# kv of a linear attention as (KP' H) Wv: G products of one PSUM bank between the K products

**Profiler page.** The page is one execution under the profiler, slowest core; times in us unless marked ns, Lnnn a source line. Parts: engine busy times, 40 slices in busy tenths (PEclk is TensorE's granted clock), DMA queues, the critical chain, the costliest instruction groups (busy, mean ns, idle before and its releaser), DMA issues.

```text
span 1700.8 us, 25401 instructions; the slowest of 8 cores (1693.3 to 1700.8 us)
## 1 busy us (share of the span) xinstructions
PE 1641.5 (97%) x8060; PEld 762.8 (45%) x8060; DVE 1015.8 (60%) x1439; ACT 935.4 (55%) x1620; POOL 326.0 (19%) x220
## 2 busy tenths in 40 slices
PE   3899999999999899999999999999999999999986
PEld 2445444444444344444444444444444444444432
DVE  4644443334325857657676576765768558685683
ACT  4545433333324566657566576665756657566553
POOL 1333343333342110120101201012010120101000
PEclk9999999999999999999999999999999999999998
DMA  9888679688633213452424524245242452423312
GB/s 272 227 240 146 148 141 132 139 114 147 130 50 56 33 26 69 92 130 50 123 54 109 130 50 124 56 106 131 50 121 56 110 129 52 118 52 110 100 26 99
DMA packets 123442, 180.74 MB, mean 106 GB/s; under 512 B 81072, under 2 KB 81072, under 8 KB 123312
## 3 DMA queue, kind: packets, MB, share of 16 engines
q1 hardware_dynamic: 110688, 138.75, 31.4%
q0 software_dynamic: 12624, 40.38, 16.5%
HBM read 168.58 MB, written 33.59 MB: 119 GB/s over the span
## 4 chain that ended last, share of the span: by engine, by line
PE 92%; DVE 2%; ACT 2%; issue 2%; DMA 1%; DVEq 0%; SPq 0%; ACTq 0%
PE PS L238 63%; PE PS L476 12%; PE PS L342 12%; PE PS L269 2%; PE PS L349 2%; DMA RST<-wkT 1%; DVE RV L789 1%; ACT junk L1012 1%; DVE RV L780 0%; ACT junk L998 0%; DVE RYF L738 0%; PE PS L227 0%; DVE RYF L573 0%; ACT junk L902 0%; PE PS L411 0%
## 5 line engine op out<-in xcount | busy, mean ns | idle before, releaser
L476 PE MATMUL PS<-RV,RST 128*128 128x512 bf16 x1024 | 244.8, 383 | 8.8 <-DVE RV L780 8.1
L573 DVE SCALAR_TENSOR_TENSOR RYF<-PS,rstd,RKB 128x1024 bf16<-128x1024 f32 x64 | 82.1, 1284 | 265.3 <-PE PS L238 260.7
L238 PE MATMUL PS<-RW,RT 128*128 128x512 bf16 x1024 | 235.5, 384 | 2.1 <-DVE RYF L573 1.6
L238 PE MATMUL PS<-RV,RT 128*128 128x512 bf16 x1024 | 231.7, 379 | 1.8 <-DVE RV L547 1.8
L238 PE MATMUL PS<-RWO,RT 128*128 128x512 bf16 x1008 | 225.5, 385 | 0.0
L238 PE MATMUL PS<-RWC,RW 128*128 128x512 bf16 x1024 | 223.8, 379 | 0.7 <-DVE RYF L738 0.7
L922 ACT ACTIVATE RYF<-PS,rstd 128x1024 bf16<-128x1024 f32 x64 | 71.3, 1114 | 277.1 <-PE PS L238 268.1
L238 PE MATMUL PS<-RST,RV 128*128 128x512 bf16 x1024 | 223.6, 379 | 0.0
L342 PE MATMUL PS<-RT,RWQ 128*128 128x512 bf16 x960 | 210.8, 379 | 0.0
L707 DVE TENSOR_TENSOR RYF<-PS,boB 128x1024 f32<-128x1024 f32 x64 | 78.4, 1225 | 218.6 <-PE PS L238 216.8
L1135 POOL TENSOR_TENSOR RKA<-RKA,RYF 128x1024 f32<-128x1024 f32 x64 | 141.8, 2216 | 299.1 <-DVE RYF L581 279.0
(11 more groups left out here) (115 smaller groups left out, 1911.7 us busy)
## 6 DMA issues: line engine op xcount, KB each, us to landing
RX<-x SPq DMA_DIRECT2D x128, 512.0 KB, 9.8
out<-RYF SPq DMA_DIRECT2D x64, 512.0 KB, 8.1
RT<-xt POOLq DMA_DIRECT2D x62, 512.0 KB, 8.7
RST<-wkT SPq DMA_DIRECT2D x8, 512.0 KB, 16.9
RST<-wvT SPq DMA_DIRECT2D x8, 512.0 KB, 17.2
RST<-wqT SPq DMA_DIRECT2D x8, 512.0 KB, 14.5
RST<-wo SPq DMA_DIRECT2D x8, 512.0 KB, 12.9
rB<-rsd SPq DMA_DIRECT2D x16, 256.0 KB, 6.3
```

The lines of the kernel that those rows point to most:

```text
L238: ins = pe.matmul(p[:, half * 512:(half + 1) * 512], lhs(kd), rhs(kd, half), start=(kd == 0), stop=(kd == NCH - 1))
L476: ins = pe.matmul(bank(b), WF[:, kd, c * 128:(c + 1) * 128], xk[:, kd, :], start=(kd == 0), stop=(kd == NCH - 1))
L573: v.scalar_tensor_tensor(KP[:, u % KPR, :], pair(pair_no("K", u)), rstd[:, u:u + 1], bkB[:, :], OP.mult, OP.add).then_inc(sem["kst"], 1)
```

**Starting point.**

| | before |
|---|---|
| time, median of 3 runs | 1712.43 us (1711.94 to 1712.80) |
| profiled execution: its span on the slowest core | 1700.8 us |
| spans of the 8 cores | 1693.3 to 1700.8 us |
| TensorE busy | 1641.5 us, 97% |
| VectorE, ScalarE, GpSimd busy | 1015.8, 935.4, 326.0 us |
| share of TensorE in the chain that ended last | 92% |
| TensorE busy in 40 to 60 and in 60 to 80 us | 14.74 and 18.16 of 20 us |
| the 64 fold matmuls of Wv | 5.2 us of TensorE |
| addition of 1,024 columns of PSUM on VectorE | 1,224 ns |

**Reference program.**

```python
# per core: x is [8192, 1024]; 16 heads of 64; LN is layernorm without gain
h   = LN(x)
q, k, v = h @ Wq + bq, h @ Wk + bk, h @ Wv + bv
qp  = relu(q @ rw) + EPS                 # per head
kp  = relu(k @ rw) + EPS                 # per head, [8192, 64]
kv  = kp.T @ v                           # per head, summed over all rows
out = (qp @ kv) / (qp @ kp.sum(rows) + EPS)
x   = x + LN(out @ Wo + bo)
g   = LN(x); gp = g moved down by one row
xr, xk = mix(g, gp, mu_r), mix(g, gp, mu_k)
x   = x + LN(sigmoid(xr @ W_r) * (relu(xk @ W_k)**2 @ W_v))
```

**Modification.** V is not computed any more. ScalarE writes the normalised rows H in bf16 (h_make), and TensorE multiplies them with kp: G = H' kp, all 1,024 by 1,024 of it, in 128 products of eight matmuls each. A product takes one bank: the rows go in 8 groups of 8 tiles, each group twice, once for either half of kp's 512-column features, and in each of the 16 stages eight K products alternate with eight G products of the stage before. VectorE adds each G product into a float32 accumulator, which lies where the staging region was. kv is then Wv' G, for the diagonal blocks alone: 64 matmuls of 128 columns (8 blocks by 8 parts of the sum) at the end of the pass, with an unfolded Wv that is loaded in the last K stage. Mean and variance of x come from bn_stats and bn_aggr on VectorE. Eight banks are taken in turn in place of three pairs. Wq and Wo are staged through one tile buffer, and W_k, W_r and W_v of the feed-forward part are loaded after the accumulators are free.

```diff
-            def v_a(u):
...
-            def kv_a(u):
...
+            def k_a(k):
+
+                s, t = k // 8, k % 8
+                p = take("K", k)
+                j, i = 2 * (s // 2) + t // 4, t % 4
+                if i == 0:
                     pe.wait_ge(sem["xt%d" % (j % 3)], 32 * (j // 3 + 1))
...
+                sl = slice(512 * (s % 2), 512 * (s % 2) + 512)
+                for kd in range(NCH):
+                    ins = pe.matmul(p, XT[j % 3][:, kd, i * 128:(i + 1) * 128],
+                                    WP[:, kd, sl],
+                                    start=(kd == 0), stop=(kd == NCH - 1))
+                ins.then_inc(sem["pk"], 1)
+
+            def g_a(q):
+
+                s, d = q // 8, q % 8
+                p = take("G", q)
+                sl = slice(512 * (s % 2), 512 * (s % 2) + 512)
+                for t in range(GS):
+                    if d == 0:
+                        pe.wait_ge(sem["hm"], GS * (s // 2) + t + 1)
+                        pe.wait_ge(sem["kmx"], KIN[8 * s + t] + 1)
+                    ins = pe.matmul(p, H[s // 2 % 2][:, t,
+                                                     d * 128:(d + 1) * 128],
+                                    KP[:, t, sl],
+                                    start=(t == 0), stop=(t == GS - 1))
+                ins.then_inc(sem["pG"], 1)
+
+            def kv_a(h, d):
+
+                pe.wait_ge(sem["gac"], 8 * (NS - 2 + h) + d + 1)
+                if d == 0:
+                    pe.wait_ge(sem["wal"], 64)
+                    pe.wait_ge(*done(6 + h))
+                for c in range(4 * h, 4 * h + 4):
+                    sl = slice(c * 128, (c + 1) * 128)
+                    ins = pe.matmul(kvP[:, sl], WA[:, d, sl], GT[:, d, sl],
+                                    start=(d == 0 and c % 4 == 0),
+                                    stop=(d == NCH - 1),
                                     skip_group_check=True)
...
+            for k in (0, 1, 2, 3, 8, 9, 10, 11, 4, 5, 6, 7):
+                k_a(k)
+            for s in range(1, NS + 1):
+                for t in range(8):
+                    if k_of(s, t) is not None:
+                        k_a(k_of(s, t))
+                    g_a(8 * (s - 1) + t)
+                    if folded(s, t) is not None:
+                        fold(folded(s, t))
+                    if s == 6 and t == 0:
+                        b2_a()
...
+                    if s == NS:
+                        kv_a(0, t)
+                        if t >= 2:
+                            kv_a(1, t - 2)
...
+            def x_stat(u):
+
+                if u >= NU:
+                    return
+                v.wait_ge(*xload(u))
+                if u >= 4:
+                    v.wait_ge(sem["mvs"], u - 3)
+                for h in range(2):
+                    v.bn_stats(bst[:, u % 4, h, :],
+                               xslot(u)[:, 512 * h:512 * h + 512]
+                               ).then_inc(sem["bst"], 1)
...
+            def k_out(k):
+                s, t = k // 8, k % 8
+                u, h = GS * (s // 2) + t, s % 2
+                sl = slice(512 * h, 512 * h + 512)
+                v.wait_ge(sem["pk"], KIN[k] + 1)
...
+                if KIN[k] == 0:
+                    v.wait_ge(sem["b1e"], 2)
+                if s >= 2:
+                    v.wait_ge(sem["pG"], 8 * (s - 1))
+                    v.wait_ge(sem["kacc"], KIN[k - 16] + 1)
+                v.scalar_tensor_tensor(KP[:, t, sl], bank(bank_no("K", k)),
+                                       rstd[:, u:u + 1], bkB[:, sl],
                                        OP.mult, OP.add
...
+            def g_out(q):
+
+                s, d = q // 8, q % 8
+                v.wait_ge(sem["pG"], q + 1)
+                p = bank(bank_no("G", q))
+                a = acc[:, s % 2, d, :]
+                if s < 2:
+                    v.tensor_copy(a, p).then_inc(sem["gac"], 1)
+                    return
+                v.wait_ge(sem["gac"], q - 15)
+                if s >= NS - 2:
+                    a = GT[:, d, 512 * (s % 2):512 * (s % 2) + 512]
+                v.tensor_tensor(a, p, acc[:, s % 2, d, :], OP.add
+                                ).then_inc(sem["gac"], 1)
...
+            for s in range(1, NS):
+                for t in range(8):
+                    if k_of(s, t) is not None:
+                        k_out(k_of(s, t))
+                    if t % 2 == 0:
+                        x_stat(4 * (s + 2) + t // 2)
+                    if t == 0:
+                        x_nmr(s + 1)
+                    if k_of(s, t) is not None:
+                        k_max(k_of(s, t))
+                    if t % 2 == 0:
+                        x_mean(4 * (s + 2) + t // 2)
+                    g_out(8 * (s - 1) + t)
...
-            def v_out(u):
...
+            def h_make(u):
...
+                g = u // GS
+                sc.wait_ge(sem["nmr"], u // 4 + 1)
                 sc.wait_ge(sem["rs"], u // 4 + 1)
+                if g >= 2:
...
+                sc.activation(H[g % 2][:, u % GS, :], xslot(u), AF.Identity,
+                              scale=rstd[:, u:u + 1], bias=nmr[:, u:u + 1]
+                              ).then_inc(sem["hm"], 1)
...
+                    if s == NS - 1 and t % 2 == 0:
+                        if t == 0:
+                            g.wait_ge(sem["hm"], NU)
+                        w_cast("wv", WA, "wal", t // 2)
+                    if s == NS - 1 and t % 2 == 1:
+                        h1_scale(0)(t // 2)
...
+            g.wait_ge(sem["pk"], 2 * NU)
...
+            for k in range(4):
+                g.wait_ge(sem["gac"], 8 * (NS - 2) + 2 * k + 2)
+                w_cast("wkf", WF, "wfl", k)
...
+            for k in range(4):
+                g.wait_ge(sem["gac"], 8 * (NS - 1) + 2 * k + 2)
+                w_cast("wr", WR, "wrl", k)
+            g.wait_ge(sem["pG"], 8 * NS)
+            for k in range(4):
+                w_cast("wvf", WV, "wvl", k)
...
-                nm = ("wkT", "wvT", "wqT", "wo")[n // 8]
+                nm = ("wkT", "wqT", "wo")[n // 8]
...
+                elif n >= NU + 4:
+                    sy.wait_ge(sem["pkv"], 2 * NCH)
+                elif n >= 8:
+                    sy.wait_ge(sem["hm"], n - 7)
                 sy.dma_start(xslot(n), xsv[:, n % NU, :]
```

More of the change, by code:

```diff
@@ L77, in build_program, with staged @@
[L77 to L81, removed]
+    NG = NU // GS
+    NS = 2 * NG
+    STEP = []
+    for c in range(8):
+        STEP += [("F", 2 * c), ("F", 2 * c + 1)]
+    STEP += [("B1", 0), ("B1", 1)]
+    for t in range(4):
+        STEP.append(("K", t))
+    for t in range(4):
+        STEP.append(("K", 8 + t))
+    for t in range(4, 8):
+        STEP.append(("K", t))
+    def staged(s, t):
+        if 1 <= s <= 8 and t in (1, 5):
+            return 6 + 2 * s + t // 4
+        return None
@@ new lines, in folded, with k_of @@
+    def folded(s, t):
+        n = staged(s, t - 2)
+        return n if n is not None and n < 16 else None
+    def k_of(s, t):
+        if s == 1:
+            return 12 + t if t < 4 else None
+        return 8 * s + t if s < NS else None
+    for s in range(1, NS + 1):
+        for t in range(8):
+            if k_of(s, t) is not None:
+                STEP.append(("K", k_of(s, t)))
+            STEP.append(("G", 8 * (s - 1) + t))
+            n = folded(s, t)
+            if n is not None:
+                STEP += [("F", 2 * n), ("F", 2 * n + 1)]
+            if s == 6 and t == 0:
+                STEP.append(("B2", 0))
+            if s == NS and t == 4:
+                STEP += [("S", 0), ("S", 1)]
+            if s == NS and t == 5:
+                STEP.append(("C", 0))
@@ new lines, in build_program, with bank_no @@
+    POS = {nm: q for q, nm in enumerate(STEP)}
+    KIN = {nm[1]: k for k, nm in enumerate(
+        [nm for nm in STEP if nm[0] == "K"])}
+    FIN = POS[("G", 8 * (NS - 1))]
+    BANK = [q % 8 if q < FIN else (q - FIN) % 6 for q in range(len(STEP))]
+    HELD = [max((r for r in range(q) if BANK[r] == BANK[q]), default=None)
+            for q in range(len(STEP))]
+    FINAL = {b: max(q for q in range(len(STEP)) if BANK[q] == b)
+             for b in range(8)}
+    def bank_no(kind, n):
+        return BANK[POS[(kind, n)]]
@@ L217, in take @@
             def take(kind, n):
[L218 to L221, removed]
+                q = HELD[POS[(kind, n)]]
+                if q is not None:
+                    pe.wait_ge(*evicted(*STEP[q]))
+                return bank(bank_no(kind, n))
             def fold(n):
-                p = take("F", n)
                 pe.wait_ge(sem["cen"], n + 1)
[L226 to L233, removed]
+                for h in range(2):
+                    p = take("F", 2 * n + h)
+                    for j in range(4):
+                        k = 4 * h + j
+                        ins = pe.matmul(p[:, j * 128:(j + 1) * 128],
+                                        centred(n)[:, k * 128:(k + 1) * 128],
```

(251 more changed lines are left out.)

372 lines of the change are left out of this document (125 added, 247 removed).

**Estimate beforehand.** TensorE was taken to bound the pass over the 64 row tiles. The terms 28.8 - 3.6 + 5.2 + 5 - 6 gave 29.4 us less, thus 1683 us, between 1674 and 1698.

**After the run.** The edit hardly moved the run time (+0.31%).

The changed kernel took 1717.42 us in the median of 17 runs, the kernel before 1712.05 us beside it: a ratio of 1.0031, 95% interval 1.0018 to 1.0045. It is slower by 5 us where 29 us less had been forecast. On the chip of the experiments, where the kernel before takes 1698 us and not 1712, it was 1711.14 against 1698.09 us, a ratio of 1.0074 (1.0056 to 1.0092). The medians are over all runs; the ratios leave out the slow runs, most of which had a die at a lower granted clock. The profiled execution of the kernel after took 1722.74 us, its span 1720.9. In every run of it the time lies 1.5 to 2.4 us above the longest span, and on the chip of the experiments it does so for the kernel before too (1697.37 against 1695.7).

A forecast was written before the change was run, and what follows sets the result against it.

The forecast's parts named there:

- Eight banks absorb late loads of x or Wq: First pass: TensorE's eight banks were to cover late loads of x or Wq, so the sum gave these no time.
- Pair products off the path: Pass over 64 row tiles: 0.45 us of pair products leaves each tile, 28.8 us less; products with Wv return 3.6 us.
- No folds of Wv: TensorE in the first pass: the eight folds of Wv go, 5.2 us less.
- A smoother start: Start, mostly 40 to 60 us: four megabytes less to load removes most of TensorE's idle time, 5 us less.
- The wait for Wv: After the first product of the last G stage: TensorE stands for Wv's late-issued fourth quarter, about 6 us more.
- The turn into the second pass as before: Between first and second pass: apart from the wait on Wv, the turn costs about what it did, no term in the sum.
- VectorE as the limit: First pass, rival: full-cost half-width instructions make VectorE's 128 steps exceed TensorE by 0.35 us each, 45 us; slower had chance 0.05.

**Why the prediction was wrong.**

The forecast was 29 us less, at 1683 us, and the kernel took 5 us more. **The step that failed** was "Eight banks absorb late loads of x or Wq": the sum put late loads at nothing. The change has one staging tile for Wq and Wo, whose next load waits for VectorE, and puts the loads of x behind it in SyncE's in-order queue. So x is issued only 5 to 8 us before VectorE needs it, where the kernel before had 49 us. In the same queue stands a store of 2,048 elements of four bytes, which takes 23 us in the median; the two x loads issued behind the first one took 24 us to land in place of 7. Eight banks hold TensorE for about 11 us of that, so it stood up to 12 us at a time and then ran for a while at a granted clock of 0.53 and 0.82.

This is the main cause, and it is shown: with the loads of Wq and Wo moved to GpSimd's queue and the stores to ScalarE's, nothing else changed, the kernel went from 1711.14 to 1682.19 us on one chip (ratio to before from 1.0074 to 0.9907). Each move alone gave half, 1696.48 and 1697.08 us. The store and its slow neighbours were in the kernel before as well, where the long lead hid them. That the store itself slows the loads beside it is read from where the slow loads lie; no run left it out or gave it larger elements.

**Pair products off the path, 28.8 us less, 3.6 us back.** Right for the tile: it takes 6.90 us in place of 7.35 wherever nothing is late.

**No folds of Wv, 5.2 us less.** Their matmuls are gone; no run shows alone what that is worth. With both moves the first pass of the slowest core ended 19.7 us earlier, all terms together.

**A smoother start, 5 us less.** Missed. TensorE was idle for 7.3 us between 40 and 80 us, where it had been for 7.1. It ran twelve K products without a stop, but faster than VectorE could evict them between statistics, and then waited 7.3 us (8.5 us with both moves) for the first G product, at a clock of 0.74 from 60 to 80 us. With the K evictions put ahead of the statistics the wait was 5.0 us and the time, 1681.86 us, no different, so what the wait is worth is open.

**The wait for Wv, 6 us more.** The mechanism was right, the size was not: 2.9 us, because the last quarter was issued at 515.1 us, 4 us and not 3 before TensorE asked for it, and landed after 6.7 us and not 8.7.

**The turn into the second pass as before.** Right for the change itself: what follows the first pass took 1171.5 us against 1170.6. With both moves it takes 1175.2 us, and TensorE waits 7.4 us at the first transposes against 3.8. The cause is open: the feed-forward weights are landing there, but they do so in the changed kernel too, which waits 3.8 us.

**What is still missing with both moves.** The kernel then gains 16 us on the kernel before, not 29.4. By an estimate from its slowest core, 7 us went in the stretch of the second store (from 200 to 300 us TensorE was idle for 4.2 us and its clock 0.97), 5 us in the second pass and 5 us at the start, and the shorter wait for Wv gave 4 back.

**VectorE as the limit** was the strongest rival, at 1728 us. It did not happen: one K and one G product cost VectorE 2.5 us of TensorE's 3.45 (2.35 had been forecast), the half-width forms are really cheaper (748 and 305 ns against 1,284 and 418), and VectorE itself stood 67.7 us on x.

**What to carry to other kernels.**

When a change reworks the order of an in-order DMA queue, work out for each load how long before its use it is issued, and hold that against the slowest landing near it, not the median: a lead of 5 to 8 us is hardly enough for a median of 7 and far too little for the 24 us beside a slow store. A load that waits for a compute engine should not stand ahead of loads that this same engine needs, as each then delays the other. A slow transfer that costs nothing may be hidden by a lead that the next change takes away.

**What the runs showed of the hardware.**

An 8 KB store in four-byte elements took 23.1 us in the median of the changed kernel's four, and single ones between 12 and 33 us over the runs. Loads on other queues were slow beside it too: with the loads of Wq and Wo on GpSimd's queue, a 512 KB load issued 10 us behind a store on SyncE's took 23.5 us, against a median of 6.4. After a stop of 12 us the granted clock did not come back in one step: 0.53 for 3.5 us, 1.00 for 8.5 us, then 0.82 for 7.5 us. The unaltered kernel before took 1712 us on the first chips and 1698 us on another, so only ratios compare across chips.
